# VectorE's order in the last rounds of a fused conv block: where tile 12's last taps and its gelu1 low part stand

### What does this kernel compute?

```python
h = batchnorm(x)                         # per-channel affine
h = irfft2(rfft2(h) * (alpha_real + 1j * alpha_imag))   # = ar*h + ai*(Hilbert-like row transform of h)
res2 = h
t = conv1x1(h, pi_w, pi_b)
y = gelu(dwconv3(t, dw_w, dw_b))         # depthwise 3x3: "taps" and gelu1
y = conv1x1(y, fpw_w, fpw_b)
y = gelu(conv1x1(y, ffn1_w, ffn1_b))     # 512 channels: gelu2
y = conv1x1(y, ffn2_w, ffn2_b)
h = conv1x1(y, po_w, po_b) + res2
out = conv1x1(h, post_w, post_b) + x
```

### What was edited?

Rounds 7 to 13 keep their order. In round 14 the last two taps of tile 12 (four instructions) move from behind tile 11's first gelu2 low part to ahead of it. In round 15 tile 12's gelu1 low part comes after one tap of tile 13 instead of after four, and the other seven taps follow it, ahead of tile 12's first gelu2 low part. No operation is added, removed or resized.

```diff
                 split_g2(u, 1)
                 res_low(t)
+                low_at = 4 if exists(t - 1) else 1
                 if exists(unit):
-                    taps(unit, early, 4)
+                    taps(unit, early, low_at)
                 split_g1(u + 1)
                 if exists(unit):
-                    taps(unit, 4, 6)
+                    taps(unit, low_at, len(TAPS))
                 if not exists(t):
                     add_out(u)
                     split_g2(u + 1, 0)
-                if exists(unit):
-                    taps(unit, 6, len(TAPS))
```

### What does the profiler show before the change?

The page is one execution under the profiler, slowest core; times in us unless marked ns, Lnnn a source line. Parts: engine busy times, 40 slices in busy tenths (PEclk is TensorE's granted clock), DMA queues, the critical chain, the costliest instruction groups (busy, mean ns, idle before and its releaser), DMA issues.

```text
span 262.7 us, 3626 instructions; the slowest of 8 cores (260.4 to 262.7 us)
## 1 busy us (share of the span) xinstructions
PE 254.6 (97%) x1310; PEld 222.9 (85%) x1310; DVE 221.2 (84%) x338; ACT 175.7 (67%) x258; POOL 16.1 (6%) x21
## 2 busy tenths in 40 slices
PE   7988999999999999999999999999999999998995
PEld 5776998998888888888888889888888888887894
DVE  0569899999999999979799799897996999595642
ACT  1466988879649677597595775975858585655550
POOL 1000000002100100101001001010010010101000
PEclk9997999999999999999999999999999999999999
DMA  6999754231768373581763705106042051545321
GB/s 187 251 292 259 196 142 113 56 77 9 155 106 202 55 175 76 75 196 35 159 140 53 174 23 79 75 8 142 2 63 86 2 88 63 75 149 78 124 77 50
DMA packets 13980, 28.68 MB, mean 109 GB/s; under 512 B 1107, under 2 KB 11979, under 8 KB 13835
## 3 DMA queue, kind: packets, MB, share of 16 engines
q1 hardware_dynamic: 10420, 22.58, 31.9%
q0 software_dynamic: 3264, 5.74, 14.9%
q10 hardware_dynamic: 279, 0.14, 0.3%
HBM read 21.90 MB, written 6.55 MB: 108 GB/s over the span
## 4 chain that ended last, share of the span: by engine, by line
PE 90%; DMA 5%; DVE 1%; SPq 1%; ACT 1%; issue 1%; DVEq 0%
PE out_ps L304 40%; PE f_ps L304 27%; PE t_ps L304 13%; PE z_ps L324 8%; DMA x_sb<-in_x 5%; PE out_ps L434 1%; PE f_ps L424 1%; PE out_ps L384 1%; ACT x_sb L505 1%; DVE w_l L700 0%; DVE res_l L724 0%; SPq L228 0%; SPq L234 0%; DVE xres_sb L776 0%; ACT w_h L576 0%
## 5 line engine op out<-in xcount | busy, mean ns | idle before, releaser
L751 DVE SCALAR_TENSOR_TENSOR acc_sb<-t_sb,vecs,acc_sb 128x480 f32<-128x480 f32 (+1 forms) x224 | 140.1, 692 | 0.2 <-ACT acc_sb L531 0.2
L557 ACT ACTIVATE g_sb<-f_ps,b 128x480 f32<-128x480 f32 (+1 forms) x56 | 35.7, 639 | 38.3 <-PE f_ps L304 38.2
L765 DVE TENSOR_TENSOR g_l<-g_sb,g_h 128x960 fp32r<-128x960 f32 (+1 forms) x28 | 31.1, 1111 | 19.9 <-ACT g_h L561 19.9
L304 PE MATMUL f_ps<-g_h,w_h 128*128 128x480 f32 (+1 forms) x112 | 42.5, 379 | 1.1 <-issue 1.0
L304 PE MATMUL f_ps<-g_h,w_l 128*128 128x480 f32 (+1 forms) x112 | 41.4, 369 | 0.0
L304 PE MATMUL out_ps<-g_l,w_h 128*128 128x480 f32 (+1 forms) x112 | 41.4, 369 | 0.0
L304 PE MATMUL out_ps<-g_h,w_l 128*128 128x480 f32 (+1 forms) x112 | 41.3, 369 | 0.0
L304 PE MATMUL f_ps<-g_l,w_h 128*128 128x480 f32 (+1 forms) x112 | 41.3, 369 | 0.0
L304 PE MATMUL out_ps<-g_h,w_h 128*128 128x480 f32 (+1 forms) x112 | 41.2, 368 | 0.0
L324 PEld LDWEIGHTS z_ps<-toep_sb,xw_sb 120*128 120x128 f32 (+1 forms) x224 | 27.2, 192 | 2.2 <-DMA xw_sb<-in_xw 1.1
L324 PE MATMUL z_ps<-toep_sb,xw_sb 120*128 120x120 f32 (+1 forms) x224 | 27.7, 275 | 0.6 <-DMA xw_sb<-in_xw 0.6
(11 more groups left out here) (69 smaller groups left out, 350.6 us busy)
## 6 DMA issues: line engine op xcount, KB each, us to landing
xw_sb<-in_xw SPq DMA_DIRECT2D x12, 480.0 KB, 6.6
x_sb<-in_x SPq DMA_DIRECT2D x12, 480.0 KB, 8.0
out<-xres_sb SPq DMA_DIRECT2D x12, 480.0 KB, 3.1
xres_sb<-in_x POOLq DMA_DIRECT2D x11, 480.0 KB, 5.9
t_sb<-in_raw_w SPq DMA_DIRECT2D x1, 1024.0 KB, 16.8
g_sb<-in_raw_w SPq DMA_DIRECT2D x1, 768.0 KB, 5.8
xw_sb<-in_xw SPq DMA_DIRECT2D x2, 320.0 KB, 5.6
x_sb<-in_x SPq DMA_DIRECT2D x2, 320.0 KB, 8.0
```

The costliest lines, as they stand in the source:

```text
L304: ins = mm(dst, stat[i][a], mov[i][b], start=(first and i == 0 and p == 0), stop=(last and i == n - 1 and p == len(PASSES) - 1))
L557: activation(g2_sb[:, c, 0:npx(t)], f1_ps[c % 2][:, 0:npx(t)], ACT.Gelu, bias=b1[:, c:c + 1]).then_inc(gelu2_done, 1)
L751: stt(a, t1_rows(tiles, k, dh, dw), tap_w(dh, dw, k), a, ALU.mult, ALU.add) \
L765: tt(g2_l[:, two, 0:npx(t)], g2_sb[:, two, 0:npx(t)], g2_h[:, two, 0:npx(t)].bitcast(f32), ALU.subtract).then_inc(g2_l_done, 1)
```

### How fast was the old version?

| what | value |
|---|---|
| time, median of 3 (lowest to highest) | 263.74 us (263.41 to 264.1) |
| span of the profiled execution, slowest core | 262.7 us (all cores 260.4 to 262.7) |
| TensorE (PE) busy | 254.6 us, 97% |
| VectorE (DVE) busy | 221.2 us, 84% |
| ScalarE (ACT) busy | 175.7 us, 67% |
| granted TensorE clock, 40 slices in tenths | 9997999999999999999999999999999999999999 |
| chain that ended last | PE 90%, DMA 5%, DVE, SPq, ACT and issue 1% each |

### What was expected?

TensorE sets the time where the change acts, with one hole before tile 12's first f_ps matmul. Closing it gives 1.14 + about 0.08 = 1.2 us, so 263.74 - 1.2 = 262.5 us, range 262.0 to 263.1.

### Did it help?

The kernel needs nearly the same time, 0.44% less.

| | before | after |
|---|---|---|
| time, median of 18 runs | 264.1 us | 262.93 us |
| lowest run | 263.41 us | 262.0 us |
| span of the profiled execution, slowest core | 262.7 us | 261.1 us |

The ratio is 0.9956, 95% interval 0.994 to 0.9972: about 1.2 us faster (264.1 - 262.93 = 1.17). In a few of the executions the cores of one die run at a lower granted clock (298.12 us is one such time of the kernel before); they are left out of every ratio and interval but not of the medians, so a ratio need not be the quotient of the medians beside it.

A forecast was written before the change was run, and what follows sets the result against it.

The forecast's parts named there:

- Where the time is lost: TensorE's stream in the tail: one hole, 1.36 us between matmul starts before tile 12's first f_ps matmul; everything behind runs back to back.
- The size: Hole ahead of tile 12's first f_ps matmul closes: 1.14 us, plus about 0.08 for the slow first matmul, 1.2 us.
- the slow first matmul: Tile 12's first f_ps matmul behind the hole takes 0.46 us against 0.38; about 0.08 us to be gained.
- The new order on VectorE: Tile 12's gelu1 low part runs about 232.6 to 233.8, some 2.6 us before TensorE asks for it.
- No giving back: Tile 13's seven other taps, 6.7 us, end near 240.5; the next gelu2 low part's high part is ready no earlier than 240.9.
- the strongest way to a slower time: Granted clock falls to 7 tenths in a 6.6 us tail slice, costing about 2 us: 264.5 us; no separate chance given.

### Why was the prediction right?

The change made the kernel 1.2 us faster, from 264.1 to 262.93 us (ratio 0.9956, interval 0.994 to 0.9972). **The cause is one hole in TensorE's stream.** TensorE sets the time from tile 11's last out_ps stage (the merged ffn2, po and post convolutions) to the end. Before, it stood idle for 0.97 us ahead of tile 12's first f_ps matmul (the next stage), which the kernel lets start only when VectorE has made the low part of tile 12's gelu1 result. That low part, one subtraction, sat behind four taps of tile 13 (eight instructions, 3.8 us) in VectorE's fixed order, although its input from ScalarE was ready 3.0 us before it started (233.23 and 236.23). In the new order it is done 2.7 us before TensorE wants it, and the matmul starts 0.22 us after the one ahead of it instead of 1.36. With one tap more ahead of the low part than before, and with two, the idle time was 1.89 and 2.82 us, and each time, as before the change, the matmul started 0.1 us after the low part ended. Point by point:

- **Where the time is lost.** The prediction read that nothing behind the hole makes up for it or adds to it. So it is: from the start of tile 11's last out_ps stage to the last VectorE instruction the kernel took 30.93 us before and takes 29.72 now.
- **The size.** Forecast: 1.14 us of hole, counted between matmul starts (1.36 - 0.22), and 0.08 for the slow first matmul, 1.2 us. Measured in that stretch: 1.21, which is the 0.97 of idle and the 0.24 by which the f_ps stage behind it fell, from 5.44 to 5.20; between the medians of 18 runs: 1.17. The forecast time of 262.5 us is 0.4 low almost wholly because it starts from 263.74, the median of three runs, and the kernel before came out at 264.1 over 18.
- **The new order on VectorE.** The low part was forecast at 232.6 to 233.8 and ran from 232.31 to 233.47, on a core whose rows are about 0.2 us earlier. The second gelu2 low part of tile 11 was forecast at 230.5 and started at 230.28, ScalarE's gelu1 of tile 12 at 230.45 and 230.15.
- **No giving back.** The forecast was that the seven taps put behind the low part hold up nothing. They took 6.56 us (6.7 forecast), and VectorE then still waited 0.75 us for the high part that the next low part needs.
- **What the prediction didn't see: the two parts of the change are not both needed.** One part is in the last round but one of taps (round 14), one in the last (round 15); the prediction took both as one chain of moves. With round 15's part alone (one tap instead of four ahead of the low part) the stretch took 29.73 us, the whole gain, and the kernel 262.9 us. With round 14's part alone (tile 12's last taps earlier) it took 29.94 us, and the kernel 263.2. Round 15's part takes six tap instructions from ahead of the low part (2.8 us), round 14's lets everything ahead of it start 1.0 us earlier, and the hole cost 1.2 us: the first closes it, the second all but 0.2 us of it, and it can be closed only once. The two times have intervals that overlap (ratios 0.9953 to 0.9984 and 0.9951 to 1.0001), so that the 0.2 us between the two parts is read from the traces, where all eight cores have it, and not shown by the times.
- **The step that was wrong: the strongest way to a slower time.** The prediction feared that the granted clock might fall in the tail once the hole is gone. On the slowest core after, the clock read 1.00 in every stretch of the tail, and the traces show that this fear had the sign reversed. The one slow slice that it was drawn from, in the first tenth of the kernel before, stood behind a hole too: TensorE idle for 1.28 us, then from 22 to 24 us a clock of 0.50 (rows below). With one tap more ahead of the low part TensorE idled 1.89 us, and behind that the granted clock fell from 1.00 to 0.50 (2.4 to 1.2 GHz) on five of eight cores; with two taps more it idled 2.82 us, and it fell on seven. The same 24 matmuls then took 7.0 us on most of these cores instead of 5.4. Those kernels took 266.23 and 267.53 us, beside 263.9 before: 2.3 and 3.6 us for 0.9 and 1.85 us of taps.

The slow slice of the kernel before, core 1, in TensorE's timeline and in the windows (the granted clock is the third figure from the end):

```profile
21.12 0.46 PE L304 MATMUL t_ps<-res_h,pi_h 128*128 128x480 f32 x1 [1.28 <-DVE res_l L724]
20.00:21.00 1.00, 0.00 (x0) 0.00 (x0) 1.00 (x2) 1.00 (x3) 0.00 (x0) 1.00 0.98 239
21.00:22.00 1.00, 0.88 (x4) 0.79 (x4) 0.80 (x3) 0.65 (x2) 0.00 (x0) 0.82 1.02 238
22.00:24.00 2.00, 2.00 (x7) 1.65 (x5) 2.00 (x6) 0.56 (x1) 0.00 (x0) 0.50 1.00 222
```

The Trainium skill, "TensorE: Matmul & The Clock Gate", Part 1, says that this clock is gated by how busy the engine has been of late, that it has a half and a full state, and that idleness is what lowers it. These traces agree: 0.50 and 1.00 are the levels seen in the stretches after the holes, with 480-column matmuls 0.40 and 0.22 us apart (a figure between them is a stretch with both), and the fall came in or behind holes and not in the dense tail. The same page of the Trainium skill, "Architectural detail", says that VectorE's queue is strictly first in, first out. The row of the low part agrees: its input was ready 3.0 us before it started, and the taps ahead of it in program order kept it waiting.

### What carries over to other kernels?

On an engine that runs in program order, look at the operation that ends a bottleneck engine's wait, and see what stands ahead of it though its inputs were ready: work with slack belongs behind it. Moving such an operation up is worth the hole and no more, so once one move has closed it, a second move that helps the same operation is worth nothing; test the parts alone before keeping both. A hole on TensorE that is lengthened costs more than its length when the granted clock falls, here 1.6 us more in most cases, so a sum of a delay should have both cases.

### What did the runs show that was not expected?

- The cost of a hole on TensorE isn't in proportion to its length. In the profiled executions idle times of 0.97, 1.89 and 2.82 us in the tail came with a fall of the granted clock on none of eight cores, on five of eight and on seven of eight. Ten of these twelve falls cost about 1.6 us (an f_ps stage of 7.0 instead of 5.4 us), one 1.3 and one 2.8 (6.77 and 8.21).
- The counts change from one execution to the next. Each core that had such a fall in the tail had a mean granted clock of 0.987 or 0.994 over the whole execution, and the others 1.00. By that mark, with clocks up to 0.994 counted, two to seven of the eight cores fell in each of the seven executions that the ratio with one tap more rests on (31 of 56), and five to seven in each of the four with two more (23 of 32), beside 11 of 264 for the kernel before in the same sessions. The slowest core was one of them in all eleven, so the time of the kernel always had the price of a fall in it. The mark doesn't say where in an execution the clock fell.
- A length of idle that decides it doesn't come out of these traces: on core 1 of the kernel before the clock fell behind 1.28 us of idle near the start, and on three cores it held behind 1.89 in the tail.
- In one execution, behind holes of the same length, the clock fell on some cores and held on others (an f_ps stage of 7.00 us on core 2, 5.45 on core 3, with one tap more). Why it was those cores wasn't tried and stays open.
- A low part that misses TensorE's slot by under 0.1 us still costs about 0.2 us: with round 14's part alone the first matmul started 0.15 us late (0.37 instead of 0.22), and the next stood 0.29 behind it instead of 0.22.
- Whether the hole would also close with the order of before, if TensorE's matmuls on the high part didn't wait for the low part, wasn't tried.
